# The scan's dt, running sums and exponentials moved from a stage of their own into the scan's block, ahead of its first unit

## The chip, the cores and the metric

The kernel runs on one core of one Trainium2 chip. The metric is the device time of one execution in microseconds. Five engines work in order, each on its own list of instructions, and wait for each other by semaphores: TensorE (PE, with its weight loads PEld), VectorE (DVE), ScalarE (ACT), GpSimd (POOL) and SyncE (SP), which here issues every DMA.

## The reference, cut to what matters

Four layers follow each other: attention, a feed-forward layer, a Mamba2 selective scan, and a routed LoRA layer. The change lies in the scan, whose heads (128) share 8 groups, over 1024 tokens cut into 8 chunks of 128:

```
dt = jnp.clip(jax.nn.softplus(dt + dt_bias), DT_MIN, DT_MAX)   # dt = 128 columns of hidden @ in_proj_w.T
dA = jnp.swapaxes(dtc, 2, 3) * A[None, None, :, None]
cs = jnp.cumsum(dA, axis=-1)                                    # running sums in each chunk
Lmat = jnp.where(tri, jnp.exp(seg), 0.0)                        # seg = cs[l] - cs[s]
decay_states = jnp.exp(cs[..., -1:] - cs)
chunk_decay = jnp.exp(cs[..., -1])
Yoff = jnp.einsum('bclhn,bchpn,bchl->bclhp', Cc, prev, jnp.exp(cs))
```

Everything in these lines up to the exponentials of the sums depends on the tokens alone and not on the group, so it is computed once, ahead of the groups' loop. What each group does is far larger: an input projection of 2304 columns, a convolution of four taps, SiLU, the scan itself, a gate, a norm, and an output projection.

## The kernel before, in words

Each layer is a stage (`nc.Block`) in which every engine runs its own list; at a stage's end all engines meet, semaphores are cleared, and the next stage begins. The scan has two stages.

**The steps' stage** (`mamba_steps_phase`, L977 to L1137) computes what doesn't depend on the group. SP issues eight loads (L1031 to L1036), ACT waits for all eight (`act.wait_ge(loaded, 128)`) and rounds the weights of dt to `w_hi`, DVE makes the rest `w_lo`. PE projects dt for eight token tiles, 96 matmuls of 128 columns (L87 to L89, called from `mm3`: a product in two parts, high times high, high times low, low times high). DVE adds the bias, ACT takes |v|, exp and ln, DVE completes the softplus, clips, and multiplies by A. PE forms the running sums (L1129), and sums after each position and over the chunk (L1135). ACT takes their exponentials (L1064, L1070), DVE splits the sums into three bfloat16 parts (L1110, L1113). SP stores all of it to DRAM: `ecs_scratch` in 16 DMAs (L1040), `par_scratch` (L1044) and `cs_scratch` (L1047), and waits until they have landed.

**The scan's stage** (`mamba_groups_phase`) runs 8 groups of 2 units each (a unit is one batch row of 512 tokens in one group). A unit projects 18 tiles of 128 channels (`proj`, 12 matmuls of 512 columns each): n = 0 is B, 1 is C, 2 to 9 are x, 10 to 17 the gate. The weights of a tile pass SP (`load_w`, a ring of two raw buffers), ACT (`w_high`, a ring of three), POOL (`w_low`, L1490) and PE. A projected tile of n below 10 goes on to ACT (`tap`), DVE (`conv`, three steps, L1792), ACT (`silu`) and PE (`turn`, a transposition). Since there are two banks for projections, `proj(n + 2)` waits for `conv(n)`.

The order on every engine is written out by hand, in a row of calls for one unit, and each row holds the head of the next unit (n = 0 to 9) between the tail of its own. So ahead of the loop stands a row for unit -1 (`row(0, -1, 1)`), of which only the head of unit 0 remains: ten projections, their convolutions and what hangs on them. This row is called the **lead-in** below; it ends where `proj(10)` of unit 0 begins. Ahead of it DVE clears the accumulator of the output (`g.acc`, L2095), and PE waits for that at L2098.

## Time and profile before

| | us |
|---|---|
| median of 3 runs (range) | 3090.55 (3087.25 to 3092.51) |
| the profiled execution | 3089.16 |
| its span, from the first to the last instruction | 3087.4 |
| from the first DMA of the steps' stage (1120.82) to the first projection of the scan (1194.28) | 73.46 |
| the lead-in, to `proj(10)` (1235.07) | 40.79 |

Times in the trace count from the start of the span. PE is busy for 91% of the span. A row of the timeline gives the start, the time that the instruction (or a run of like ones) took, the engine, the line, output and inputs, and in brackets how long the engine had been idle and what released it. Successive matmuls overlap in the rows: the distance from one start to the next is what one costs.

### The profile page before, as it was taken

How to read it: one execution, taken by the hardware profiler on the slowest of the kernel's cores; microseconds unless marked ns; L12 is line 12 of the kernel's file. 1: busy time of each engine (PE TensorE's matmuls, PEld its weight loads, DVE VectorE, ACT ScalarE, POOL GpSimd, SP SyncE). 2: the span in 40 equal slices, each digit the busy share in tenths (PEclk: the TensorE clock that was granted, in tenths of full speed). 3: DMA queues.
4: the chain of work that ended last, by engine and by line, in shares of the span. 5: the costliest groups of instructions: out<-in, count | busy, mean ns of one | idle time of the engine just before them, and what ended most of it. 6: DMA issues, size and time to landing. Idle time of an engine off the chain costs nothing.

```text
span 3087.4 us, 47403 instructions
## 1 busy us (share of the span) xinstructions
PE 2803.3 (91%) x14376; PEld 2195.5 (71%) x14440; DVE 1899.3 (62%) x3658; ACT 1482.6 (48%) x2465; POOL 1073.1 (35%) x872
## 2 busy tenths in 40 slices
PE   7999999999969955999999999999999999999998
PEld 5777777777748744677677777777777777777776
DVE  3655565555644234766766766766666766766786
ACT  2433344333434123565564565565455455456453
POOL 1111121111000001544444544554554554554553
PEclk9999999999979957999999999999999999999998
DMA  3101001001012013222222222222222222222121
GB/s 117 55 28 34 24 27 34 27 27 34 8 55 71 21 50 99 73 67 66 67 70 62 69 68 63 76 60 69 70 70 64 66 70 70 63 67 79 54 83 42
DMA packets 112071, 179.02 MB, mean 58 GB/s; under 512 B 25312, under 2 KB 37456, under 8 KB 111760
## 3 DMA queue, kind: packets, MB, share of 16 engines
q1 hardware_dynamic: 111872, 176.51, 19.7%
q8 instruction: 107, 1.75, 0.2%
q14 instruction: 92, 0.75, 0.1%
HBM read 165.18 MB, written 11.27 MB: 57 GB/s over the span
## 4 chain that ended last, share of the span: by engine, by line
PE 38%; issue 10%; POOL 6%; DVE 6%; ACT 1%; DMA 0%; DVEq 0%; POOLq 0%; another core or an unknown queue 0%; ACTq 0%; SPq 0%
PE scan_ps_a L87 6%; PE scan_ps_a L89 6%; PE scan_ps_a L88 6%; PE scan_ps_r L2153 3%; PE scan_ps_out L87 3%; POOL scan_w_lo L1490 3%; PE scan_ps_out L88 3%; PE scan_ps_out L89 3%; PE scan_ps_r L2165 2%; PE scan_ps_r L2176 2%; PE scan_ps_l L2139 2%; DVE scan_cv L1792 1%; DVE scan_dec L1832 1%; POOL scan_y L1520 1%; PE scan_ps_r L2121 1%
## 5 line engine op out<-in xcount | busy, mean ns | idle before, releaser
L1490 POOL TENSOR_TENSOR scan_w_lo<-scan_w_raw,scan_w_hi 128x512 fp32r<-128x512 f32 x288 | 406.8, 1421 | 509.8 <-ACT scan_w_hi L1586 509.8
L87 PE MATMUL scan_ps_a<-all_xnT_hi,scan_w_hi 128*128 128x512 f32 x1152 | 482.3, 419 | 39.5 <-DVE scan_ones L2096 23.1
L89 PE MATMUL scan_ps_a<-all_xnT_hi,scan_w_lo 128*128 128x512 f32 x1152 | 454.8, 395 | 0.0
L88 PE MATMUL scan_ps_a<-all_xnT_lo,scan_w_hi 128*128 128x512 f32 x1152 | 454.2, 394 | 0.0
L1792 DVE SCALAR_TENSOR_TENSOR scan_cv<-scan_ps_a,scan_conv,scan_cv 128x511 f32<-128x511 f32 (+2 forms) x480 | 358.6, 747 | 154.1 <-ACT scan_cv L1615 142.8
L1832 DVE TENSOR_TENSOR scan_dec<-scan_dec,scan_cbm 128x512 f32<-128x512 f32 x256 | 282.9, 1137 | 26.7 <-ACT scan_dec L1660 26.6
L87 PEld LDWEIGHTS scan_ps_a<-all_xnT_hi,scan_w_hi 128*128 128x128 f32 x1152 | 218.7, 190 | 100.3 <-issue 28.9
L87 PE MATMUL scan_ps_out<-scan_wo_hi,scan_yg_hi 128*128 128x512 f32 x512 | 217.0, 424 | 62.8 <-DVE scan_yg_lo L1889 61.5
L519 ACT ACTIVATE attn_prob<-attn_prob,attn_row_min 128x128 f32<-128x128 f32 (+3 forms) x256 | 144.9, 566 | 259.7 <-DVE attn_row_min L617 256.7
L89 PEld LDWEIGHTS scan_ps_a<-all_xnT_hi,scan_w_lo 128*128 128x128 f32 x1152 | 218.9, 190 | 48.5
L88 PEld LDWEIGHTS scan_ps_a<-all_xnT_lo,scan_w_hi 128*128 128x128 f32 x1152 | 219.1, 190 | 45.3 <-issue 3.8
L1586 ACT ACTIVATE scan_w_hi<-scan_w_raw 128x512 fp32r<-128x512 f32 x288 | 178.7, 626 | 123.2 <-DMA scan_w_raw<-in_m_w_in 90.5
L1615 ACT ACTIVATE scan_cv<-scan_ps_a,scan_conv 128x512 f32<-128x512 f32 x160 | 124.1, 776 | 203.9 <-PE scan_ps_a L89 201.7
L88 PE MATMUL scan_ps_out<-scan_wo_lo,scan_yg_hi 128*128 128x512 f32 x512 | 212.2, 414 | 0.0
L89 PE MATMUL scan_ps_out<-scan_wo_hi,scan_yg_lo 128*128 128x512 f32 x512 | 210.8, 412 | 0.0
L465 POOL TENSOR_TENSOR attn_wo_lo<-attn_wo_raw,attn_wo_hi 128x512 fp32r<-128x512 f32 x32 | 41.0, 1281 | 425.7 <-ACT attn_wo_hi L548 425.7
L1660 ACT ACTIVATE scan_dec<-scan_ps_l 128x512 f32<-128x512 f32 x256 | 145.4, 595 | 65.5 <-PE scan_ps_l L2140 63.1
L87 PEld LDWEIGHTS scan_ps_out<-scan_wo_hi,scan_yg_hi 128*128 128x128 f32 x512 | 102.6, 200 | 97.7 <-issue 69.2
L1512 POOL TENSOR_TENSOR scan_y<-scan_y,scan_ecs 128x1024 f32<-128x1024 f32 x48 | 129.7, 2702 | 120.4 <-DVE scan_ecs L1858 120.4
L753 PE MATMUL attn_ps_o<-attn_probT,attn_val 128*128 128x512 f32 (+3 forms) x512 | 148.4, 432 | 0.7 <-DVE attn_probT L633 0.7
L1668 ACT ACTIVATE scan_yg_hi<-scan_y 128x1024 fp32r<-128x1024 f32 x64 | 67.9, 1060 | 160.5 <-PE scan_ps_out L89 120.1
L2153 PE MATMUL scan_ps_r<-scan_dec,scan_xdt 128*64 128x128 f32 x2048 | 140.3, 279 | 2.8 <-DVE scan_dec L1832 2.8
(305 smaller groups left out, 6511.5 us busy)
## 6 DMA issues: line engine op xcount, KB each, us to landing
scan_w_raw<-in_m_w_in SPq DMA_DIRECT2D x288, 256.0 KB, 2.7
scan_ecs<-ecs_scratch SPq DMA_DIRECT2D x96, 256.0 KB, 4.0
scan_wo_raw<-in_m_w_out SPq DMA_DIRECT2D x64, 256.0 KB, 2.8
attn_wq_raw<-in_w_qk SPq DMA_DIRECT2D x40, 256.0 KB, 2.8
attn_wo_raw<-in_w_o SPq DMA_DIRECT2D x32, 256.0 KB, 2.9
all_acc<-in_w_gate_up SPq DMA_DIRECT2D x24, 256.0 KB, 2.8
val_scratch<-attn_prob SPq DMA_DIRECT2D x16, 256.0 KB, 2.3
attn_val<-val_scratch SPq DMA_DIRECT2D x16, 256.0 KB, 2.6
```

Source lines behind the costliest of these rows:

```text
L87: pe.matmul(out, l_hi, r_hi, start=start, stop=False)
L88: pe.matmul(out, l_hi, r_lo, start=False, stop=False)
L89: return pe.matmul(out, l_lo, r_hi, start=False, stop=stop)
L519: act.activation(prob[:, q, 0:nk], prob[:, q, 0:nk], ACT.Exp, bias=row_min[:, q:q + 1], scale=-1.0, accum_out=row_sum[:, q:q + 1]).then_in ...
L753: mm = pe.matmul(ps_o[:, k * P:SEQ], val[:, b, k, :], probT[:, i % 2, k, k * P:SEQ], start=k == 0, stop=k == QT - 1)
L1490: pool.tensor_tensor(w_lo[n % RING][:, :, :], w_raw[n % RAW][:, :, :], f32(w_hi[n % RING][:, :, :]), ALU.subtract).then_inc(w_lo_done, 1)
L1512: pool.tensor_tensor(y_of(n)[:, :, :], y_of(n)[:, :, :], ecs[:, :, :], ALU.add)\
L1586: act.activation(w_hi[n % RING][:, :, :], w_raw[n % RAW][:, :, :], ACT.Copy)\
L1660: act.activation(dec[:, 4 * q:4 * q + 4, :], ps_l[n % 2][:, :] .rearrange("p (h n) -> p h n", h=4), ACT.Exp).then_inc(l_exp, 1)
L1792: ins = dve.scalar_tensor_tensor(out=cv[n % 2][:, k:SEQ], in0=bank[:, 0:SEQ - k], scalar=conv_sb[:, n, CONV_K - 1 - k:CONV_K - k], in1=cv[ ...
L1832: dve.tensor_tensor(part, part, cbm[:, :].rearrange("p (a n) -> p a n", a=1) .broadcast_to([P, 4, CHUNK]), ALU.mult).then_inc(m_done, 1)
L2153: mm = pe.matmul(bank[k % 2 * MP:(k % 2 + 1) * MP, k // 2 * P:(k // 2 + 1) * P], xdt[:, c, hh * MP:(hh + 1) * MP], dec[:, hh, :], start=Tr ...
```

## The change

The steps' stage is gone. Its work is now part of the lead-in, in the scan's stage, in buffers that the scan uses later: the three `y` buffers hold dt, its exponentials and dt times A; `state` holds the running sums; `dec` and `gate` hold the constants and the bfloat16 parts; `g.acc` holds the parameters for all groups. The weights of dt go through the second raw buffer of the projections and the third slot of `w_hi` and `w_lo`. PE waits only for the constant one (`ones_set`). The clearing of `g.acc` moved from DVE, ahead of the lead-in, to POOL, between the low parts of the weights of tiles 10 and 11, since the parameters in `g.acc` have to be stored first. Dt is handled in two halves of four token tiles, each with its own Abs, Exp and Ln. The first group's parameters are copied inside the chip instead of being read back from DRAM. Every group's constants still go to DRAM and back as before. The rows of the loop and behind it are unchanged.

SP's queue before and now, at the stores. `ecs_scratch`, `par_scratch` and `cs_scratch` are the stores, `scan_w_raw` the weights of a tile, `scan_wo_raw` those of the output projection. Before:

```order
L1040 DMA ecs_scratch<-steps_ecs 8x8x128 x16
L1044 DMA par_scratch<-steps_par 128x8x384
L1047 DMA cs_scratch<-steps_parts 128x3072
L1027 UNCONDITIONAL_BRANCH
L1347 UNCONDITIONAL_BRANCH
L1407 DMA scan_conv<-in_m_conv 128x50
L1357 DMA scan_w_raw0<-in_m_w_in 128x512
L1357 DMA scan_w_raw1<-in_m_w_in 128x512
```

Now, from the weights of tile 5 on:

```order
L1294 DMA scan_w_raw1<-in_m_w_in 128x512
L1268 DMA ecs_scratch<-scan_ecs 8x8x128 x16
L1294 DMA scan_w_raw0<-in_m_w_in 128x512
L1302 DMA scan_wo_raw0<-in_m_w_out 128x512
L1294 DMA scan_w_raw1<-in_m_w_in 128x512
L1279 DMA cs_scratch<-scan_gate 128x3072
L1294 DMA scan_w_raw0<-in_m_w_in 128x512
L1294 DMA scan_w_raw1<-in_m_w_in 128x512
L1274 DMA par_scratch<-all_acc 128x8x384
L1294 DMA scan_w_raw0<-in_m_w_in 128x512
```

The stores stood ahead of all loads of the scan, with a change of stage between; now the sixteen stand between the weights of tiles 5 and 6, and the two large ones ahead of tiles 8 and 10.

ACT's list before, from the first Abs on (`steps_e`, in place, holds the softplus's exponentials) to the first weights of the scan:

```order
L1057 ACTIVATE steps_e<-steps_v 128x1024
L1059 ACT_TABLE_LOAD
L1059 ACTIVATE steps_e<-steps_e 128x1024
L1061 ACT_TABLE_LOAD
L1061 ACTIVATE steps_e<-steps_e 128x1024
L1064 ACT_TABLE_LOAD
L1064 ACTIVATE steps_ecs<-steps_ps_cs0 128x512
```

ACT's list now, from the end of dt's second half (`scan_y1`) to the first weights after `silu(0)` and on to `silu(1)` (`scan_c_ch`):

```order
L1563 ACT_TABLE_LOAD
L1563 ACTIVATE scan_ecs<-scan_ps_out 128x512
L1563 ACTIVATE scan_ecs<-scan_ps_l0 128x512
L1567 ACTIVATE all_acc<-scan_ps_l1 128x4x8x16
L1633 ACT_TABLE_LOAD
L1633 ACTIVATE scan_b_ch<-scan_cv0 128x512
L1585 ACTIVATE scan_w_hi1<-scan_w_raw0 128x512
L1567 ACT_TABLE_LOAD
L1567 ACTIVATE all_acc<-scan_ps_out 128x4x8x16
...
L1633 ACT_TABLE_LOAD
L1633 ACTIVATE scan_c_ch<-scan_cv1 128x512
```

The exponentials of the sums now stand between the SiLUs and weights of the first unit, and the function tables are loaded eight times in the lead-in with dt (twice each for Exp and Ln of the two halves, then Exp, SiLU, Exp, SiLU) instead of three times in the steps' stage and once in the lead-in.

POOL's list now, at the end of the lead-in (before, the last four low parts stood there without the MEMSET):

```order
L1449 TENSOR_TENSOR scan_w_lo0<-scan_w_raw1,scan_w_hi0 128x512
L1449 TENSOR_TENSOR scan_w_lo1<-scan_w_raw0,scan_w_hi1 128x512
L1443 MEMSET all_acc 128x4096
L1449 TENSOR_TENSOR scan_w_lo2<-scan_w_raw1,scan_w_hi2 128x512
L1228 UNCONDITIONAL_BRANCH
```

The clearing stands ahead of the low part of tile 11, and the end of DVE's lead-in waits for it (`acc_clear`).

The diff, cut to its core; of the written-out orders the first lines stand:

```diff
-def mamba_steps_phase(nc, g, m, c_neg_a, c_tri, c_after, c_sel_r, c_sel_l, c_mask, w_dt, dt_bias):
...
-                sp.wait_ge(stored, 32 * (MG + 1))
...
-                act.wait_ge(loaded, 128)
...
+        sel_r = dec[:, :, :].rearrange("p h n -> p (h n)")
+        dt_v, dt_e, dt_a = y
+        cs_sum = state[:, :].rearrange("p (c l) -> p c l", c=TT)
...
+        sum_bank = [ps_l[1], ps_out, ps_l[0], ps_l[1]]
+        dt_hi, dt_lo = w_hi[RING - 1], w_lo[RING - 1]
...
+                    def load_dt_w():
+                        sp.dma_start(w_raw[1][:, :, :], start.dt_w).then_inc(dt_w_loaded, 16)
...
+                    def store_ecs():
+                        sp.wait_ge(ecs_done, 2)
+                        for k in range(2 * MG):
+                            at = k // 2 * GHM + k % 2
+                            sp.dma_start(m.ecs_dram[k // 2, :, k % 2].rearrange("c t l -> t c l"),
+                                         ecs[at:k // 2 * GHM + GHM:2, :, :]).then_inc(ecs_stored, 16)
...
+                    if ahead:
+                        load_first(); load_dt_w(); load_bias(); load_w(b + 1, 0); load_consts(); load_w(b + 1, 1)
+                        load_conv(b + 1); load_tri(); load_w(b + 1, 2); load_w(b + 1, 3); load_w(b + 1, 4)
+                        load_w(b + 1, 5); store_ecs(); load_w(b + 1, 6); load_wo(b + 1, 0); load_w(b + 1, 7)
+                        store_cs(); load_w(b + 1, 8); load_w(b + 1, 9); store_par(); load_w(b + 1, 10)
...
+                    def clear_acc():
+                        pool.wait_ge(par_stored, 16)
+                        pool.wait_ge(first_par, 1)
+                        pool.memset(g.acc[:, :, :], 0.0).then_inc(acc_clear, 1)
...
+                        w_low(b + 1, 5); w_low(b + 1, 6); w_low(b + 1, 7); w_low(b + 1, 8); w_low(b + 1, 9)
...
+                    def dt_w_high():
+                        act.wait_ge(dt_w_loaded, 16)
+                        act.activation(dt_hi[:, :, :], w_raw[1][:, :, :], ACT.Copy).then_inc(dt_hi_done, 1)
...
+                    def exp_cs(n):
+                        act.wait_ge(cs_taken, n + 1)
+                        act.activation(ecs[:, side(n), :], by_tile(cs_bank[n]), ACT.Exp).then_inc(ecs_done, 1)
...
+                    if ahead:
+                        dt_w_high(); dt_abs(0); dt_exp(0); dt_log(0); w_high(b + 1, 0); dt_abs(1); w_high(b + 1, 1)
+                        dt_exp(1); dt_log(1); w_high(b + 1, 2); tap(b + 1, 0); w_high(b + 1, 3); exp_cs(0); exp_cs(1)
+                        exp_sums(0); silu(b + 1, 0); w_high(b + 1, 4); exp_sums(1); tap(b + 1, 1); w_high(b + 1, 5)
+                        tap(b + 1, 2); take_b(b + 1); exp_sums(2); exp_sums(3); silu(b + 1, 1); tap(b + 1, 3)
+                        w_high(b + 1, 6); silu(b + 1, 2); tap(b + 1, 4); silu(b + 1, 3); w_high(b + 1, 7)
...
+                    def dt_w_low():
+                        dve.wait_ge(dt_hi_done, 1)
+                        dve.tensor_tensor(dt_lo[:, :, :], w_raw[1][:, :, :], f32(dt_hi[:, :, :]), ALU.subtract)\
+                           .then_inc(dt_lo_done, 1)
...
+                    def split_cs(n):
+                        if n == 0:
+                            dve.wait_ge(cs_taken, 2)
+                        else:
+                            dve.wait_ge(part_step, n)
+                        if n % 2 == 0:
+                            dve.tensor_copy(parts[:, :, n // 2, :], cs_sum[:, :, :]).then_inc(part_step, 1)
+                        else:
+                            dve.tensor_tensor(cs_sum[:, :, :], cs_sum[:, :, :], parts[:, :, n // 2, :], ALU.subtract)\
+                               .then_inc(part_step, 1)
...
+                    def first_is_done():
...
+                        dve.wait_ge(acc_clear, 1)
+                        dve.sem_inc(par_loaded, 16 * NPAR_LOADS)
...
+                    if ahead:
+                        dt_w_low(); add_dt_bias(0); softplus(0); clip_dt(0); add_dt_bias(1); times_a(0); copy_consts()
+                        keep_first_dt(0); keep_dt(0); softplus(1); clip_dt(1); times_a(1); keep_first_dt(1)
+                        take_cs(0); take_cs(1); conv(b + 1, 0); split_cs(0); keep_dt(1); split_cs(1); split_cs(2)
+                        split_cs(3); split_cs(4); conv(b + 1, 1); conv(b + 1, 2); conv(b + 1, 3); conv(b + 1, 4)
...
-                dve.memset(g.acc[:, :, :], 0.0).then_inc(acc_clear, 1)
-                dve.memset(ones[:, :], 1.0).then_inc(acc_clear, 1)
-                dve.wait_ge(acc_clear, 2)
+                dve.memset(ones[:, :], 1.0).then_inc(ones_set, 1)
+                dve.memset(ones_mat, 1.0).then_inc(ones_set, 1)
...
+                    def project_dt(n):
+                        pe.wait_ge(dt_lo_done, 1)
+                        for k in range(n * HALF, (n + 1) * HALF):
+                            rows, at = slice(k * P, (k + 1) * P), k % HALF * MH
+                            for c in range(HT):
+                                mm = mm3(pe, ps_l[n][:, at:at + MH], g.xnT_hi[:, c, rows], g.xnT_lo[:, c, rows],
+                                         dt_hi[:, c, :], dt_lo[:, c, :], c == 0, c == HT - 1)
+                        mm.then_inc(dt_mm, 1)
...
+                    if ahead:
+                        project_dt(0); project_dt(1); proj(b + 1, 0, ps_a[0]); sum_dt_a(0); cumulate(0)
+                        proj(b + 1, 1, ps_a[1]); cumulate(1); sum_dt_a(1); turn(b + 1, 0, ps_r[1])
+                        conv_took(b + 1, 0); proj(b + 1, 2, ps_a[0]); sum_dt_a(2); sum_dt_a(3)
+                        conv_took(b + 1, 1); proj(b + 1, 3, ps_a[1]); conv_took(b + 1, 2); proj(b + 1, 4, ps_a[0])
+                        turn(b + 1, 2, ps_r[2]); btok_took(b + 1); turn(b + 1, 3, ps_r[1])
+                        conv_took(b + 1, 3); proj(b + 1, 5, ps_a[1]); banks_taken()
...
-                pe.wait_ge(acc_clear, 2)
+                pe.wait_ge(ones_set, 2)
```

## Rows read from the trace of the kernel before

**Rows 1.** The page: busy us of each engine, share of the span, instructions

```profile
PE 2803.3 (91%) x14376; PEld 2195.5 (71%) x14440; DVE 1899.3 (62%) x3658; ACT 1482.6 (48%) x2465; POOL 1073.1 (35%) x872
```

**Rows 2.** Windows: stretch, its length, busy us (instructions), PEclk, DMA share, GB/s

```profile
1120.80:1131.76 10.96, 0.00 (x1) 0.00 (x1) 0.91 (x3) 0.63 (x1) 0.00 (x0) 0.50 0.61 161
1131.76:1152.50 20.74, 20.74 (x96) 20.55 (x96) 2.38 (x5) 0.00 (x0) 0.00 (x0) 0.50 0.00 1
1152.50:1163.20 10.70, 0.01 (x1) 0.04 (x1) 4.58 (x7) 7.02 (x6) 0.00 (x0) 0.50 0.00 0
1163.20:1172.40 9.20, 7.95 (x24) 5.16 (x24) 5.92 (x7) 3.59 (x6) 0.00 (x0) 0.72 0.06 14
1172.40:1188.60 16.20, 0.00 (x0) 0.00 (x0) 0.00 (x0) 0.00 (x0) 0.00 (x0) 0.59 0.49 170
1188.60:1194.28 5.68, 0.00 (x0) 0.00 (x1) 3.48 (x2) 1.26 (x2) 1.64 (x3) 0.50 0.33 97
1194.28:1235.07 40.79, 35.91 (x149) 27.81 (x149) 23.02 (x32) 22.88 (x36) 13.63 (x11) 0.90 0.36 103
```

**Rows 3.** Timeline of SP: start, us, line, DMA, count

```profile
1120.82 0.34 SPq L1031 DMA_DIRECT2D steps_w_raw<-in_m_w_in  x1
1121.21 0.42 SPq L1032 DMA_DIRECT2D steps_bias<-in_m_dt_bias  x1
...
1168.33 11.67 SPq L1040 DMA_DIRECT2D ecs_scratch<-steps_ecs  x16
```

**Rows 4.** DMA issues: count, KB each, median us to landing

```profile
scan_w_raw<-in_m_w_in SPq DMA_DIRECT2D x288, 256.0 KB, 2.7
```

**Rows 5.** Timeline of ACT

```profile
1130.35 0.63 ACT L1054 ACTIVATE steps_w_hi<-steps_w_raw 128x512 fp32r<-128x512 f32 x1 [11.07 <-DMA steps_mask<-in_m_c_mask]
...
1154.34 1.28 ACT L1059 ACT_TABLE_LOAD   x1
1155.63 1.06 ACT L1059 ACTIVATE steps_e<-steps_e 128x1024 f32<-128x1024 f32 x1
```

**Rows 6.** Timeline of DVE

```profile
1131.01 0.69 DVE L1077 TENSOR_TENSOR steps_w_lo<-steps_w_raw,steps_w_hi 128x512 fp32r<-128x512 f32 x1 [9.93 <-ACT steps_w_hi L1054]
...
1190.73 3.47 DVE L2095 MEMSET all_acc<- 128x4096 f32 x1 [18.36 <-issue]
...
1211.00 2.32 DVE L1792 SCALAR_TENSOR_TENSOR scan_cv<-scan_ps_a,scan_conv,scan_cv 128x511 f32<-128x511 f32 x3 [5.39 <-ACT scan_cv L1615]
```

**Rows 7.** Timeline of PE

```profile
1194.28 0.79 PE L87 MATMUL scan_ps_a<-all_xnT_hi,scan_w_hi 128*128 128x512 f32 x1 [23.13 <-DVE scan_ones L2096]
...
1198.28 0.63 PE L87 MATMUL scan_ps_a<-all_xnT_hi,scan_w_hi 128*128 128x512 f32 x1
1198.71 0.57 PE L88 MATMUL scan_ps_a<-all_xnT_lo,scan_w_hi 128*128 128x512 f32 x1
1199.12 0.39 PE L89 MATMUL scan_ps_a<-all_xnT_hi,scan_w_lo 128*128 128x512 f32 x1
1199.35 0.39 PE L87 MATMUL scan_ps_a<-all_xnT_hi,scan_w_hi 128*128 128x512 f32 x1
...
1205.16 0.63 PE L2121 MATMUL scan_ps_r<-all_ident,scan_b_ch 128*128 128x128 f32 x4 [2.90 <-ACT scan_b_ch L1634]
...
1217.31 0.47 PE L87 MATMUL scan_ps_a<-all_xnT_hi,scan_w_hi 128*128 128x512 f32 x1
...
1235.07 0.49 PE L87 MATMUL scan_ps_a<-all_xnT_hi,scan_w_hi 128*128 128x512 f32 x1
...
1238.62 0.58 PE L87 MATMUL scan_ps_a<-all_xnT_hi,scan_w_hi 128*128 128x512 f32 x1
```

**Rows 8.** POOL by line: count, busy us, mean ns of one, idle before

```profile
L1490 POOL TENSOR_TENSOR scan_w_lo<-scan_w_raw,scan_w_hi 128x512 fp32r<-128x512 f32 x288 | 406.8, 1421 | 509.8 <-ACT scan_w_hi L1586 509.8
...
L143 POOL MEMSET norm_half<- 128x8 f32 x3 | 0.3, 104 | 259.8 <-POOLq L82 259.5 <-POOLq L2484 0.3
...
L1568 POOL MEMSET scan_half<- 128x1 f32 x1 | 0.1, 99 | 78.2 <-POOLq L82 78.2
```

More of the change, by code:

```diff
@@ L1140, in mamba_groups_phase @@
-def mamba_groups_phase(nc, g, m, end, w_in, conv, d_chan, norm_w, w_out):
+def mamba_groups_phase(nc, g, m, start, end, w_in, conv, d_chan, norm_w, w_out):
     with ExitStack() as st:
@@ L1350, in row, with load_bias @@
                 def row(i, b, there, last=False):
+                    ahead = b < 0
+                    def load_dt_w():
+                        sp.dma_start(w_raw[1][:, :, :], start.dt_w).then_inc(dt_w_loaded, 16)
+                    def load_bias():
+                        sp.dma_start(bias, start.dt_bias.rearrange("(a n) -> a n", a=1).broadcast_to([P, MH]))\
+                          .then_inc(bias_loaded, 16)
+                        sp.dma_start(neg_a, start.neg_a).then_inc(bias_loaded, 16)
@@ new lines, in load_tri, with load_consts @@
+                    def load_tri():
+                        sp.dma_start(tri, start.tri).then_inc(tri_loaded, 16)
+                        sp.dma_start(after_tri, start.after).then_inc(tri_loaded, 16)
+                    def load_consts():
+                        sp.dma_start(sel_r[0:SEL_ROWS, :], start.sel_r).then_inc(sel_loaded, 16)
+                        sp.dma_start(sel_l[0:SEL_ROWS, :], start.sel_l).then_inc(sel_loaded, 16)
+                        sp.dma_start(mask_raw, start.mask).then_inc(sel_loaded, 16)
@@ L1355, in load_w @@
                         group = ds(i + u // BATCH, 1)
+                        if ahead and n == 1:
+                            sp.wait_ge(dt_lo_done, 1)
                         sp.wait_ge(w_lo_done, upto(i, NW, u, n - RAW + 1))
@@ L1581, in w_high @@
                             return
+                        if ahead and n == RING - 1:
+                            act.wait_ge(dt_mm, 2)
                         act.wait_ge(w_loaded[n % RAW], i * (16 * BATCH * (NW // RAW)) + u * (16 * (NW // RAW))
@@ L2399, in mamba_phase @@
             ident_bf = p.sb("ident_bf", [P, P], BF16)
[L2401 to L2402 removed]
+        class Start:
+            neg_a, tri, after, sel_r, sel_l, mask, dt_w = c_neg_a, c_tri, c_after, c_sel_r, c_sel_l, c_mask, w_in[0]
+        Start.dt_bias = dt_bias
+        mamba_groups_phase(nc, g, Shared, Start, end, w_in[1:].rearrange("(g n) p k c -> g n p k c", g=MG), conv, d_chan, norm_w, w_out)
 def mamba_layouts(in_proj_w, conv_w, conv_b, dt_bias, d_skip, norm_w, out_proj_w):
```

331 lines of the change are left out of this document (181 added, 150 removed).

## The prediction

> **What bounds the kernel now.** The first view is the page: PE is busy for 91% of the span [rows 1], so work on other engines is worth something only where PE waits for it. The second view finds such a place: cut into windows, the stretch from 1120.8 to 1194.3 us gives PE 28.7 busy us of 73.5 [rows 2]. Of the six windows ahead of the lead-in PE has work in two only: the projection of dt (20.74 us) and the running sums (7.95 us). The reader is to see three kinds of idle time. Ahead of the projection PE waits for weights; between projection and sums it waits for the softplus on ACT and DVE; and from 1172.4 to 1194.3, 21.9 us, PE has nothing, since the stores are issued and land, the stage changes, the first weights of the scan are loaded, and DVE clears the accumulator. The third view, the timelines, names the releasers: ACT's first step waited for the last of eight loads (11.07 us idle, the mask) [rows 5], and PE's first projection of the scan for DVE's clearing [rows 6, 7]. Nothing overlaps here, so every microsecond of this stretch is on the path; what replaces it decides.
>
> **Part 1: the start, -6.0 us.** SP's first DMA of the block is at 1120.82, and an issue takes 0.39 us [rows 3]. The weights of dt now stand third, so they are issued at about 1121.6 and land 2.7 us later [rows 4]; ACT's rounding (0.63) [rows 5] and DVE's subtraction (0.69) [rows 6] end at 1125.7. Before, PE began at 1131.76 [rows 2], because ACT waited for all loads. The matrices that follow (bias, A, triangles) are needed 10 us later.
>
> **Part 2: the projection of dt, 0.** Its 96 matmuls are the same, and the granted clock was 0.50 through all 20.74 us and in the window ahead of it [rows 2]: the level of 1.2 GHz. I keep that; it ends at 1146.5 instead of 1152.5.
>
> **Part 3: what stood between, -41.8 us.** From 1152.5 to 1194.28 is 41.8 us [rows 2]. Now `proj(0)` stands right behind the projection of dt. Its weights are ready: they are loaded by 1126, ACT rounds them after the first half's exponentials, near 1142, and POOL's low part takes 1.4 us more [rows 8].
>
> **Part 4: what the lead-in gains in length, +5.8 us.** The lead-in before took 40.8 us to `proj(10)` [rows 7]. Now the same engines hold the sums, the exponentials and the stores as well. I walk it from t = 0 at `proj(0)`, each step with the row of before.
>
> `proj(0)`: low clock for about 4.2 us as before (a matmul each 0.43 us up to 1198.7, 0.23 us after) [rows 7], then full: 4.7 us. Running sums and sums after: their 12 matmuls took 7.95 us at a mean clock of 0.72 [rows 2], so 5.7 us at full level (an estimate from that row); about half of it lies before `turn(0)`. With `proj(1)` (12 x 0.23) the second running sum ends at t = 10.2. DVE's second copy (0.7) and `conv(0)` (2.32) [rows 6] end at 13.3. Meanwhile ACT does two exponentials and a table load (0.6, 0.6, and 1.28 for the load) [rows 5]; `silu(0)` ends at 14.0, and `turn(0)` starts at 14.1. Before it started 10.9 us after `proj(0)` [rows 7]: +3.2.
>
> PE has then idled for about 3 us, as before (2.90) [rows 7], so `proj(2)` costs 4.4 us, until 18.9. The other two sums lie beside DVE, which is later: it splits the running sums between `conv(0)` and `conv(1)`. Its window of before holds two copies and the five split steps in 5.92 us [rows 2], so 4.5 for the split, and 0.4 for keeping dt. `conv(1)` ends at 13.3 + 4.9 + 2.3 = 20.6, `proj(3)` and `proj(4)` at 26.2.
>
> The sixteen stores on SP start when the second exponential of the sums is done, t = 11.6, and hold SP for 11.67 us [rows 3]. The weights of tile 6 are behind them: issued at 23.2, landed at 25.9. ACT takes them (0.6) ahead of `silu(2)`, `tap(4)` and `silu(3)` (about 0.6 to 0.8 each), so `turn(3)` and with it `proj(5)` come at 28.9, against 23.0 before (1217.31 less 1194.28) [rows 7]: +5.9. From `proj(5)` to `proj(10)` both are paced by the same circle of projection, tap, convolution and SiLU: 17.8 us before [rows 7], 17.7 by the walk. The two large stores moved 2.3 MB in the window before 1188.6 (0.49 of the DMA) [rows 2]; behind them the weights of tiles 8 and 10 still land several us before ACT reaches them. `proj(10)` stands at t = 46.6, +5.8.
>
> **Part 5: the clearing on POOL, 0.** No row shows a large clearing on POOL. From below: the small ones differ by 5 ns for 7 columns [rows 8], 0.7 ns a column, 2.9 us for 4096. From above: eight low parts of 512 columns, 8 x 1.42 = 11.4 us [rows 8]. I take 3.5 us, the same clearing on DVE [rows 6], since it is nearest in kind and the small rows agree. It is behind the low part of tile 10, which ends at about 45.3 by the walk (weights behind `par_scratch`, rounded after `silu(7)`); the low part of tile 11 then ends at 50.2. `proj(11)` started 3.55 us after `proj(10)` before [rows 7], so it wants that part at 50.1: covered just so. At 11.4 us the cover is gone and 7.9 us are added. DVE's last wait of the lead-in is for this clearing too; behind it wait the first copy and the weighing of unit 0, which DVE reaches later than PE's `proj(11)`.
>
> **The sum.** -6.0 - 41.8 + 5.8 = -42.0. The walk leaves out the hops from engine to engine (1131.70 to 1131.76 from DVE to PE, 0.06) [rows 2, 6]; some fifteen on the path make 1.0. So -41.0: the profiled execution goes from 3089.16 to 3048.2, and the median, which stands 1.4 above it, to 3049.5. The units behind the lead-in run in an unchanged order, shifted as a whole.
>
> **Bounds of part 4.** If all inserted work were hidden, it would cost 0: 3043.7. If nothing of ACT's and DVE's dt work overlapped, the softplus and sums windows of before (10.70 + 9.20) [rows 2] would stay on the path: 41.0 - (19.9 - 5.8) = 26.9 gained, 3063.7.
>
> The trace has 1.28 us for a table load, and the exponential starts 0.01 us behind it (1154.34, 1155.63) [rows 5]. The Trainium skill (ScalarE: Activation LUTs, "What ACT_TABLE_LOAD costs") speaks against the change here: it has a switch cost a drain of about 1.38 us on top, 2.66 in all. Six loads fall between `proj(0)` and `silu(1)`; by the page up to 6 x 1.38 = 8.3 us would be added, 3057.8. By that row there is no drain to see, and the sum goes by the row.
>
> **The rivals.**
> *The clock rises in the projection of dt.* In the block PE idles only 4.9 us ahead of it now, not 10.96 [rows 2]. At full level a matmul costs 0.23 against 0.43 [rows 7], so 20.7 us would be 11.1, 9.6 less: 3039.9. Against it: the row of 20.74 us stayed at 0.50 for its whole length, with PE never idle in it [rows 2]. The Trainium skill (TensorE: Matmul & The Clock Gate, "What you observe") has sustained matmuls of 128 columns raise the clock to its full level; by that rule this rival would hold, and before it should have held as well, which the row denies.
> *The in-order queues bind.* ACT was busy 22.88 us of the lead-in's 40.79 [rows 2], and gets some 13 us more after `proj(0)`; a SiLU behind a load behind sixteen stores stops PE, and each gap may bring the low clock back, as the one of 2.90 us did [rows 7]. Nothing overlapping gives 3063.7; with low clock in four more projections (12 x 0.2 x about 0.8 each), 3071.
> *Slower: the clearing on POOL.* If it costs by the column as the small row of eight does in whole (104 / 8 = 13 ns a column) [rows 8], it takes 53 us. The low part of tile 11 would end at t = 99.7, 49.6 us later than wanted: 3099. It turns the change into a loss from about 44.5 us on. The difference of the two small rows speaks against it.
> *No change.* The lists show the work moved and the stage gone, so an equal time needs a stall of 41 us that nothing in the rows has; I leave it 2 in 100.
>
> **How the numbers follow.** The forecast, with its own range of 3043 to 3058, has 0.69, the clock 0.08, the queues 0.17, the clearing 0.04, no change 0.02. The range of 8 in 10 takes in the clock's rival at the low end and part of the queues' at the high end: 3039 to 3064. A measurement of this kernel can tell about 0.2% (6 us) from no change: faster 0.94, within 0.02, slower 0.04.
>
> **What would show it.** In the profile after: dt's first matmul some 5 us after the block's first DMA, at clock 0.50; `proj(0)` directly behind the 96th; `turn(0)` about 14 and `proj(5)` about 29 us later, with ACT released there by the weights of tile 6; POOL's clearing at 3 to 4 us, and `proj(11)` not released by POOL; `proj(10)` near 1193; the rows behind it as before. A clearing above 10 us, PE gaps above 5 us in the lead-in, or a projection of dt that runs at 2.4 GHz would make the number wrong, and a different pace of the loop's units the whole argument.

## The result, and the profile after

The changed kernel takes 3050.13 us in the median of four runs (3048.25 to 3056.03), the kernel before 3090.56 (3087.25 to 3092.51): a ratio of 0.9877, with a 95% interval of 0.986 to 0.9894, or 40.4 us less. The prediction said 3049.5. The profiled execution took 3048.25 us, its span is 3046.5.

The times below are counted from the block's first DMA, since the stage ahead of it ends at another moment in every run (1120.82 before, 1122.85 after). From there to `proj(10)` it was 114.25 us before (1235.07 less 1120.82) [rows 3, 7] and is 72.94 now: 41.3 less. The rest, from `proj(10)` to the span's end, is 1852.3 us before and 1850.7 now.

The page's busy row after, and windows over the three new stretches (length, busy us and instructions of PE, PEld, DVE, ACT, POOL, then PEclk, DMA share, GB/s):

```profile
PE 2802.9 (92%) x14440; PEld 2192.5 (72%) x14440; DVE 1895.2 (62%) x3662; ACT 1483.4 (49%) x2472; POOL 1076.6 (35%) x873
```

```profile
1122.85:1128.15 5.30, 0.00 (x0) 0.03 (x1) 0.92 (x3) 0.63 (x1) 0.10 (x1) 0.50 0.56 126
1128.15:1148.66 20.51, 20.51 (x96) 20.51 (x97) 2.78 (x3) 4.97 (x6) 1.27 (x1) 0.50 0.34 94
1148.66:1195.79 47.13, 40.69 (x174) 30.41 (x174) 38.04 (x53) 34.10 (x50) 14.86 (x11) 0.94 0.41 125
```

They answer to [rows 1] and [rows 2]. Over the whole span no engine's busy time moved by more than 4.1 us, so what went is in the main PE's waiting. Its idle time from the block's first DMA to `proj(10)` was 49.6 us (114.25 less the busy 20.74 + 7.95 + 35.91 and a few hundredths) and is 11.8 now (72.94 less 61.2). The difference, 37.9, and 3.4 us less of busy PE (64.6 against 61.2: sums and lead-in at a mean clock of 0.94 now, 0.72 and 0.90 before) make the 41.3.

SP's timeline after, which answers to [rows 3] (start, us, line, DMA, count):

```profile
1122.85 0.34 SPq L1261 DMA_DIRECT2D scan_d<-in_m_d_chan  x1
...
1123.71 0.42 SPq L1244 DMA_DIRECT2D scan_w_raw<-in_m_w_in  x1
...
1161.21 11.67 SPq L1268 DMA_DIRECT2D ecs_scratch<-scan_ecs  x16
1172.92 0.44 SPq L1294 DMA_DIRECT2D scan_w_raw<-in_m_w_in  x1
```

ACT's, which answers to [rows 5]:

```profile
1126.65 0.63 ACT L1547 ACTIVATE scan_w_hi<-scan_w_raw 128x512 fp32r<-128x512 f32 x1 [5.34 <-DMA scan_w_raw<-in_m_w_in]
...
1140.11 1.28 ACT L1555 ACT_TABLE_LOAD   x1
1141.40 0.63 ACT L1555 ACTIVATE scan_y<-scan_y 128x512 f32<-128x512 f32 x1
...
1175.44 0.63 ACT L1585 ACTIVATE scan_w_hi<-scan_w_raw 128x512 fp32r<-128x512 f32 x1 [0.82 <-DMA scan_w_raw<-in_m_w_in]
```

PE's, which answers to [rows 7] (the number in brackets is the idle time before, and what ended it):

```profile
1128.15 0.45 PE L87 MATMUL scan_ps_l<-scan_w_hi,all_xnT_hi 128*128 128x128 f32 x1 [7.47 <-DVE scan_w_lo L1793]
...
1148.66 0.73 PE L87 MATMUL scan_ps_a<-all_xnT_hi,scan_w_hi 128*128 128x512 f32 x1
...
1150.90 0.55 PE L89 MATMUL scan_ps_a<-all_xnT_hi,scan_w_lo 128*128 128x512 f32 x1
1151.29 0.40 PE L87 MATMUL scan_ps_a<-all_xnT_hi,scan_w_hi 128*128 128x512 f32 x1
...
1158.69 1.13 PE L2217 MATMUL scan_ps_l<-scan_gate,scan_y 128*128 128x128 f32 x8 [1.37 <-issue]
...
1163.66 0.66 PE L2255 MATMUL scan_ps_r<-all_ident,scan_b_ch 128*128 128x128 f32 x4 [2.50 <-ACT scan_b_ch L1633]
...
1178.12 0.63 PE L2255 MATMUL scan_ps_r<-all_ident,scan_xs 128*128 128x128 f32 x4 [0.82 <-ACT scan_xs L1633]
1178.51 0.47 PE L87 MATMUL scan_ps_a<-all_xnT_hi,scan_w_hi 128*128 128x512 f32 x1
...
1195.79 0.48 PE L87 MATMUL scan_ps_a<-all_xnT_hi,scan_w_hi 128*128 128x512 f32 x1
...
1199.46 0.50 PE L87 MATMUL scan_ps_a<-all_xnT_hi,scan_w_hi 128*128 128x512 f32 x1
```

The reader sees, in order: dt's first matmul 5.30 us after the first DMA; `proj(0)` directly behind the 96th; its matmuls a step of 0.43 us apart up to 1151.3 and 0.23 after; the second running sum, late by 1.37 us; `turn(0)`, `turn(3)` with `proj(5)` behind it, `proj(10)` and `proj(11)`.

DVE's and POOL's timelines hold what was not foreseen. DVE, the clipping and the multiplication by A, first and second half, and one step of the split of the running sums:

```profile
1144.74 1.40 DVE L1809 TENSOR_SCALAR scan_y<-scan_y 128x512 f32<-128x512 f32 x1
...
1149.58 0.68 DVE L1818 TENSOR_TENSOR scan_y<-scan_y,scan_gate 128x512 f32<-128x512 f32 x1
...
1155.49 1.42 DVE L1809 TENSOR_SCALAR scan_y<-scan_y 128x512 f32<-128x512 f32 x1
1156.95 1.64 DVE L1818 TENSOR_TENSOR scan_y<-scan_y,scan_gate 128x512 f32<-128x512 f32 x1
...
1164.87 1.65 DVE L1839 CAST scan_gate<-scan_state 128x1024 bf16<-128x1024 f32 x1
```

The same step of the split in the kernel before, in a stage in which POOL had no work:

```profile
1169.69 0.69 DVE L1110 CAST steps_parts<-steps_cs 128x1024 bf16<-128x1024 f32 x1
```

POOL:

```profile
1144.58 1.27 POOL L1449 TENSOR_TENSOR scan_w_lo<-scan_w_raw,scan_w_hi 128x512 fp32r<-128x512 f32 x1 [21.63 <-ACT scan_w_hi L1585]
...
1155.34 2.70 POOL L1449 TENSOR_TENSOR scan_w_lo<-scan_w_raw,scan_w_hi 128x512 fp32r<-128x512 f32 x2 [2.79 <-ACT scan_w_hi L1585]
...
1164.21 1.77 POOL L1449 TENSOR_TENSOR scan_w_lo<-scan_w_raw,scan_w_hi 128x512 fp32r<-128x512 f32 x1 [6.17 <-ACT scan_w_hi L1585]
...
1194.63 3.54 POOL L1443 MEMSET all_acc<- 128x4096 f32 x1
1198.12 2.53 POOL L1449 TENSOR_TENSOR scan_w_lo<-scan_w_raw,scan_w_hi 128x512 fp32r<-128x512 f32 x2
```

The same multiplication takes 0.68 us for the first half and 1.64 for the second, and the step of the split 1.65 instead of 0.69. The four slow rows (both clippings, the second multiplication and the step of the split) each lie beside a low part on POOL.

### The profile page after: what moved, and what is told of

The parts are those of the page before. It is cut to its first block, busy times and chain, and to the rows that moved or that the text cites. A ratio compares the mean times of both kernels' runs of the same rounds, so it can differ in the third digit from the quotient of the medians.

```text
span 3046.5 us, 47442 instructions
## 1 busy us (share of the span) xinstructions
PE 2802.9 (92%) x14440; PEld 2192.5 (72%) x14440; DVE 1895.2 (62%) x3662; ACT 1483.4 (49%) x2472; POOL 1076.6 (35%) x873
## 4 chain that ended last, share of the span: by engine, by line
PE 39%; issue 10%; DVE 6%; POOL 6%; ACT 1%; SPq 0%; DMA 0%; DVEq 0%; POOLq 0%; ACTq 0%
PE scan_ps_a L87 6%; PE scan_ps_a L89 6%; PE scan_ps_a L88 6%; PE scan_ps_r L2287 4%; PE scan_ps_out L87 3%; PE scan_ps_out L88 3%; PE scan_ps_out L89 3%; POOL scan_w_lo L1449 2%; PE scan_ps_r L2299 2%; PE scan_ps_r L2310 2%; PE scan_ps_l L2273 2%; DVE scan_cv L1877 1%; PE scan_ps_l L2274 1%; DVE scan_dec L1920 1%; POOL scan_y L1479 1%
## 5 line engine op out<-in xcount | busy, mean ns | idle before, releaser
L87 PE MATMUL scan_ps_a<-all_xnT_hi,scan_w_hi 128*128 128x512 f32 x1152 | 481.2, 418 | 16.2 <-issue 13.7
```

Source lines behind the costliest of these rows:

```text
L87: pe.matmul(out, l_hi, r_hi, start=start, stop=False)
```

## The experiments

Whole times of one kernel differ by 5 us and more from run to run, most of it outside the place of the change: of each pair of units the second takes about 116 or about 118.5 us, in no relation to the edits (in the trace after, between ACT's copies of B, one for each unit, at 1278.18 and 1388.28 lie 110.1 us, and to the next at 1504.21 115.9). So the small experiments are read in the trace, from the block's first DMA on; the ratio of whole times to the kernel before stands beside it.

| kernel | dt's first matmul | proj(0) | proj(10) | whole time to before (95%) |
|---|---|---|---|---|
| before | 10.94 | 73.46 | 114.25 | 1 |
| dt's weights first | 4.14 | 66.67 | 107.08 | 0.9984 (0.9974 to 0.9993) |
| clearing earlier | 11.39 | 73.77 | 114.19 | 1.0011 (1.0002 to 1.0021) |
| stores on two queues | 11.39 | 69.40 | 110.22 | 0.9995 (0.9985 to 1.0004) |
| after | 5.30 | 25.81 | 72.94 | 0.9877 (0.986 to 0.9894) |
| empty stage | | 25.67 | 73.29 | 0.9877 (0.986 to 0.9893) |
| clearing twice | | 25.70 | 73.02 | 0.9881 (0.9864 to 0.9897) |
| stores spread | | 25.74 | 72.77 | 0.9882 (0.9865 to 0.9899) |
| proj(0) between dt's halves | | 15.46 | 73.29 | 0.9879 (0.9862 to 0.9896) |
| POOL held back | | 25.77 | 72.27 | 0.9864 (0.9843 to 0.9884) |
| proj(0) first | 9.97 | 4.84 | 68.99 | 0.986 (0.9838 to 0.9883) |
| both of these | 9.91 | 4.92 | 69.27 | 0.9856 (0.984 to 0.9873) |
| and tile 0 finished early | 9.82 | 4.83 | 69.47 | 0.9867 (0.985 to 0.9883) |
| and the stores spread | | 4.80 | 67.11 | 0.9873 (0.9854 to 0.9892) |

### Parts of the gain, on the kernel before

**The start alone.** dt's weights get a semaphore of their own:

```diff
-                sp.dma_start(w_raw[:, :, :], w_dt).then_inc(loaded, 16)
+                sp.dma_start(w_raw[:, :, :], w_dt).then_inc(w_here, 16)
...
-                act.wait_ge(loaded, 128)
+                act.wait_ge(w_here, 16)
```

> Kernel before, with one part of the change: the weights of dt have a semaphore of their own, and ACT's rounding waits for that load alone, not for all eight. Theory: the start was late because of the wait for the last of the loads, so dt's first matmul comes about 4 us after the block's first DMA instead of 10.94, and proj(10) 7.0 us earlier by the trace (114.25 becomes 107.3 us after the block's first DMA). Rival: the eight transfers share the DMA engines, so that the weights land late too; then under 2 us are gained.

SP's first DMA and PE's first matmul of dt:

```profile
1127.96 0.34 SPq L1032 DMA_DIRECT2D steps_w_raw<-in_m_w_in  x1
```

```profile
1132.10 0.47 PE L87 MATMUL steps_ps_dt<-steps_w_hi,all_xnT_hi 128*128 128x128 f32 x1 [6.31 <-DVE steps_w_lo L1078]
```

4.14 us instead of 10.94, and `proj(10)` 7.2 us earlier. The wait for the last of eight loads was the cause of the late start; the transfers do not hold the weights up. The whole time fell by 0.16%, 4.9 us.

**The clearing alone.** DVE clears in the idle time of the steps' stage:

```diff
+                dve.memset(g.acc[:, :, :], 0.0)
...
-                dve.memset(g.acc[:, :, :], 0.0).then_inc(acc_clear, 1)
-                dve.wait_ge(acc_clear, 2)
+                dve.wait_ge(acc_clear, 1)
```

> Kernel before, with one edit: DVE clears the accumulator while it waits for the first loads of the steps' stage, instead of at the start of the scan's block. The releaser's row said that proj(0) waited for DVE's 3.47 us of clearing. Theory: the first weights of the scan, rounded and split, end only 0.3 us ahead of it (1193.99 against 1194.28), so the clearing hid behind them and 0.2 to 0.3 us are gained. Rival (the releaser taken at its word): about 3.4 us are gained, 110.8 us from the block's first DMA to proj(10) instead of 114.25.

DVE's clearing in its new place, and PE's first matmul of `proj(0)`:

```profile
1123.19 3.47 DVE L1076 MEMSET all_acc<- 128x4096 f32 x1 [0.80 <-issue]
```

```profile
1195.89 0.76 PE L87 MATMUL scan_ps_a<-all_xnT_hi,scan_w_hi 128*128 128x512 f32 x1 [23.35 <-POOL scan_w_lo L1491]
```

`proj(0)` is where it was (73.77 against 73.46; counted from dt's first matmul, 62.38 against 62.52); only the name of its releaser changed, from DVE's `ones` [rows 7] to POOL's low part. The releaser that a row shows is the last of several, here by 0.3 us; what taking it away is worth is the distance to the next one, not its own length. The whole time is 0.1% longer, for which the trace has no place in the edit.

**The stores' issue alone.** Half of the sixteen go out on ACT's queue:

```diff
-                for h in range(2 * MG):
+                for h in range(MG):
...
+                act.wait_ge(ecs_done, 2)
+                for h in range(MG, 2 * MG):
...
+                    act.dma_start(m.ecs_dram[h // 2, :, h % 2].rearrange("c t l -> t c l"),
```

> Kernel before, with eight of the sixteen stores of the exponentials issued on ACT's queue instead of SP's, so that the 11.67 us of issue are halved. Theory: in the stage of its own SP's issuing stands on the path (PE idles 21.9 us from the sums to proj(0)), so about 5.5 us are gained: proj(10) comes 108.7 us after the block's first DMA instead of 114.25. Rival: the stage's end waits for the 2.3 MB to land and not for their issue; then under 2 us are gained.

SP's timeline, the kernel before first, then the experiment:

```profile
1180.58 0.57 SPq L1047 DMA_DIRECT2D cs_scratch<-steps_parts  x1
1188.86 0.34 SPq L1407 DMA_DIRECT2D scan_conv<-in_m_conv  x1
```

```profile
1169.85 5.93 SPq L1040 DMA_DIRECT2D ecs_scratch<-steps_ecs  x8
...
1176.36 0.79 SPq L1047 DMA_DIRECT2D cs_scratch<-steps_parts  x1
1185.88 0.34 SPq L1412 DMA_DIRECT2D scan_conv<-in_m_conv  x1
```

`proj(0)` and `proj(10)` come 4.0 us earlier, not 5.5: between the two expectations. (Counted from dt's first matmul, which came 0.45 us later in this run, it is 4.5.) The issue was on the path, but so was the landing behind it: from the store of the parts to the next block's first DMA lie 8.28 us before and 9.52 here, where ACT's queue was still issuing. The whole time does not show it (0.9995).

**A stage change alone**, put into the kernel after:

```diff
+        with ExitStack() as gap:
+            q = Room(nc, gap, "gap")
...
+                    dve.memset(tick[:, :], 0.0).then_inc(ticked, 1)
...
+                    sp.wait_ge(ticked, 1)
```

> Kernel after, with an empty stage (one memset of a column on DVE, one wait of SP) put ahead of the scan's block: the price of a stage change by itself. Theory: 1.5 to 2 us, so that of the 41 us gained the change of stage is a small part. Rival: a stage change is itself the large cost, 5 us or more.

All engines around it (the last work of the stage ahead, the empty stage, the block's first DMA):

```profile
1122.20 0.69 DVE L198 TENSOR_TENSOR all_xnT_lo<-norm_ps_tr,all_xnT_hi 128x512 fp32r<-128x512 f32 x1 [0.49 <-ACT all_xnT_hi L235]
1123.79 0.06 DVE L2559 MEMSET gap_tick<- 128x1 f32 x1 [0.89 <-PEq L82]
1124.65 0.34 SPq L1261 DMA_DIRECT2D scan_d<-in_m_d_chan  x1
```

From DVE's end to the first DMA it is 1.76 us here and 0.82 in the kernel after (1122.03 to 1122.85): an empty stage costs 0.9 us, about half of what was expected. So the border of the old stage is a small part of the 41.3 us; the large part is its chain of steps and stores, which ran with PE empty.

### Parts of the new lead-in, on the kernel after

**POOL's cover.** The clearing twice, with a wait between:

```diff
                         pool.memset(g.acc[:, :, :], 0.0).then_inc(acc_clear, 1)
+                        pool.wait_ge(acc_clear, 1)
+                        pool.memset(g.acc[:, :, :], 0.0).then_inc(acc_clear, 1)
```

> Kernel after, with POOL's clearing of the accumulator done twice. Theory: POOL's low parts of tiles 11 and 12 stand behind it and the first one ended just as proj(11) began, so a second 3.54 us has no cover: proj(11) starts 3.4 to 3.6 us later after proj(10) (7.1 us instead of 3.67), and is released by POOL. Rival: there is slack, and less than 1 us shows.

PE's first matmul of `proj(11)`:

```profile
1200.51 0.51 PE L87 MATMUL scan_ps_a<-all_xnT_hi,scan_w_hi 128*128 128x512 f32 x1 [3.37 <-POOL scan_w_lo L1451]
```

7.24 us behind `proj(10)`, against 3.67: 3.57 more, the whole second clearing. The first one lies in a gap that it just fills. By the next unit the price has grown: ACT's copy of B there comes 161.16 us after the block's first DMA instead of 155.33. No run shows what adds the rest.

**The stores ahead of tile 6.**

```diff
-                        load_w(b + 1, 5); store_ecs(); load_w(b + 1, 6); load_wo(b + 1, 0); load_w(b + 1, 7)
-                        store_cs(); load_w(b + 1, 8); load_w(b + 1, 9); store_par(); load_w(b + 1, 10)
+                        load_w(b + 1, 5); store_ecs(0); load_w(b + 1, 6); store_ecs(1); load_wo(b + 1, 0); load_w(b + 1, 7)
+                        store_cs(); store_ecs(2); load_w(b + 1, 8); store_ecs(3); load_w(b + 1, 9); store_par(); load_w(b + 1, 10)
```

> Kernel after, with the sixteen stores issued in four pieces of four, the loads of tiles 6, 7 and 8 between the pieces. Theory: the weights of tile 6 are released from behind 11.67 us of issuing, ACT's 0.82 us wait for them goes, and proj(5) comes about 0.8 us earlier (29.85 us after proj(0) becomes 29.0); by proj(10) 0 to 1 us of it is left. Rival: the step is paced by the SiLU and the tap, and nothing changes; or a later load now lands late and proj(8) to proj(10) lose 1 us or more.

ACT's rounding of tile 6, and PE at `turn(3)`:

```profile
1170.05 0.62 ACT L1585 ACTIVATE scan_w_hi<-scan_w_raw 128x512 fp32r<-128x512 f32 x1
```

```profile
1173.54 0.63 PE L2255 MATMUL scan_ps_r<-all_ident,scan_xs 128*128 128x128 f32 x4 [1.04 <-ACT scan_xs L1633]
```

ACT's wait is gone, and PE waits for `silu(3)` all the same, 1.04 us instead of 0.82; `proj(5)` stands 29.74 us behind `proj(0)`, against 29.85. The rival holds. On ACT `silu(3)` stands behind `tap(4)`, which now waits for `proj(4)` (ACT idle for 0.91 us), and `conv(3)` ends only 0.27 us ahead of `silu(3)` (1172.51, 1172.78). Both hang on `proj(3)`, and DVE, not SP, brings that late: `proj(3)` waits for the bank that `conv(1)` reads (PE idle for 0.40 us, 0.41 in the kernel after), and `conv(1)` stands behind DVE's splitting of the running sums.

**What sets the clock.** On PE `proj(0)` moves between dt's halves, and ACT rounds its weights earlier:

```diff
-                        project_dt(0); project_dt(1); proj(b + 1, 0, ps_a[0]); sum_dt_a(0); cumulate(0)
+                        project_dt(0); proj(b + 1, 0, ps_a[0]); project_dt(1); sum_dt_a(0); cumulate(0)
```

> Kernel after, with proj(0) moved between the two halves of dt's projection on PE, and ACT's rounding of its weights moved ahead of dt's first softplus. It asks what brings the clock up. Theory: the clock follows the kind of work; proj(0)'s wide matmuls of 512 columns raise it, and the second half of dt's projection (10.25 us at clock 0.50) then runs with the full level for most of it: up to 4 us are gained, at proj(1). Rival: the clock falls back or stays at 0.50 in the second half, and PE reaches proj(1) within 0.5 us of the time it did. By either, POOL's low part of tile 0 no longer lies beside DVE's clipping of the first half, which took 1.40 us there; if POOL's work slows DVE, it takes about 0.4 us now.

Windows over `proj(0)` and over dt's second half, then PE's next instruction:

```profile
1139.77:1144.90 5.13, 5.13 (x15) 4.02 (x15) 0.69 (x1) 4.04 (x5) 0.00 (x0) 0.53 0.00 0
1144.90:1150.35 5.45, 5.38 (x49) 5.24 (x47) 1.12 (x2) 0.42 (x1) 0.00 (x0) 1.00 0.00 0
```

```profile
1151.78 2.04 PE L2231 MATMUL scan_ps_l<-scan_y,scan_gate 128*128 128x512 f32 x2 [1.50 <-DVE scan_y L1818]
```

The clock's part of the theory holds: behind `proj(0)` dt's 48 matmuls ran at the full level, in 5.5 us instead of 10.25. But `proj(1)` came at 30.70 instead of 31.50, and `proj(10)` not at all earlier (73.29): the gain only brought dt's second half back to where it had been with `proj(0)` behind it, and everything behind waits for that half's softplus. DVE's clipping of the first half, no longer beside POOL, took 0.43 us instead of 1.40.

**POOL beside DVE.**

```diff
-                        w_low(b + 1, 0); w_low(b + 1, 1); w_low(b + 1, 2); w_low(b + 1, 3); w_low(b + 1, 4)
+                        w_low(b + 1, 0); w_low(b + 1, 1); pool.wait_ge(dt_a_done, 2)
+                        w_low(b + 1, 2); w_low(b + 1, 3); w_low(b + 1, 4)
```

> Kernel after, with POOL's low part of tile 2 held back until DVE has multiplied both halves of dt by A, so that POOL is idle beside the second half's clipping and multiplication. Theory: DVE's small operations are slowed by POOL's low parts beside them (1.42 and 1.64 us, against 0.68 for the same multiplication of the first half); alone they take 0.4 and 0.7 us, the 1.37 us that PE waits ahead of the second running sum go, and turn(0) comes about 1.3 us earlier (15.0 us after proj(0) becomes 13.7). Rival: DVE's times do not change, since they are set by what it reads (PSUM or the number of planes), and the delay of POOL costs 0 to 2 us.

DVE, the same two steps of the second half as above:

```profile
1153.44 0.43 DVE L1810 TENSOR_SCALAR scan_y<-scan_y 128x512 f32<-128x512 f32 x1
1153.90 0.69 DVE L1819 TENSOR_TENSOR scan_y<-scan_y,scan_gate 128x512 f32<-128x512 f32 x1
```

0.43 and 0.69 instead of 1.42 and 1.64, and no idle PE ahead of the second running sum: POOL was the cause of these two. The step of the split, which this edit leaves beside a low part, took 1.65 us again. But `turn(0)` came 0.65 us earlier (14.35 behind `proj(0)`, not 13.7), and so did `proj(10)` (72.27). In this run `proj(0)` kept the low clock longer, so that `proj(1)` began 6.62 us behind it instead of 5.69, and that put a floor under the sum. The other three runs with this order on PE (empty stage, clearing twice, stores spread) have 6.25 to 6.72, so the 5.69 of the kernel after is the early one.

### Versions that the experiments point to

**`proj(0)` first**, on PE, and its weights first on SP and ACT:

```diff
-                        project_dt(0); project_dt(1); proj(b + 1, 0, ps_a[0]); sum_dt_a(0); cumulate(0)
+                        proj(b + 1, 0, ps_a[0]); project_dt(0); project_dt(1); sum_dt_a(0); cumulate(0)
```

> Kernel after, with proj(0) moved ahead of both halves of dt's projection on PE, its weights loaded and rounded first; the two DMAs of load_first go behind the others. Theory, from the run with proj(0) between the halves, where dt's second half ran at the full level (a matmul each 0.112 us): proj(0)'s wide matmuls raise the clock once, 5.0 us at the low level, and all 96 matmuls of dt then take 10.7 instead of 20.5 us. dt's second half is ready 21 us after the block's first DMA instead of 25.8, the second running sum starts at 31 instead of 35.8, and proj(10) at about 68.2 instead of 72.9: 4 to 5 us gained, about 0.9985 of the kernel after. Rival: the clock falls back among the narrow matmuls, dt ends at 25 us or later and nothing is gained or 1 us lost.

Windows over `proj(0)` and over all of dt's projection:

```profile
1127.88:1132.95 5.07, 5.07 (x12) 4.01 (x13) 0.41 (x1) 0.00 (x0) 0.00 (x0) 0.51 1.02 295
1132.95:1143.85 10.90, 10.89 (x97) 10.70 (x96) 0.69 (x1) 4.46 (x5) 0.00 (x0) 1.00 0.02 8
```

All 96 ran at the full level, in 10.9 us instead of 20.51; dt's second half is there at 20.8 instead of 25.8, the second running sum starts at 31.6 instead of 35.8, and `proj(10)` stands at 68.99: 3.95 us gained. It stays gained: ACT's copy of B in the next unit comes at 151.0 us instead of 155.3.

**With POOL held back too** (the edit shown above).

> The kernel with proj(0) first, and POOL's low part of tile 2 held back until DVE has multiplied both halves of dt by A. Theory: the two edits stand in different places and add up, another 0.6 to 1.3 us, proj(10) at about 67.4. Rival: with dt ready sooner, DVE's operations of the second half fall beside other low parts, or ACT's tap becomes the bound, and the second edit adds under 0.3 us.

`turn(0)` came another 2.0 us earlier (34.58 against 36.57), `proj(10)` 0.3 later. The rival's result with another cause: ACT now waited 1.81 us for the weights of tile 6, PE idled 1.12 and 0.82 ahead of `turn(2)` and `turn(3)`, and `proj(5)` took 4.43 us at a mean granted clock of 0.61 instead of 2.85 us at 1.00.

**With tile 0 finished beside dt's projection** (`tap(0)`, `conv(0)`, `silu(0)` ahead of the first softplus, `turn(0)` behind dt):

```diff
-                        dt_w_low(); add_dt_bias(0);
+                        dt_w_low(); conv(b + 1, 0); add_dt_bias(0);
```

> The kernel of both edits, with the first tile finished in the idle time of ACT and DVE beside dt's projection: tap(0), conv(0), silu(0) ahead of the first softplus, turn(0) behind dt's second half. Theory: DVE's chain (copies of the running sums, conv(0), the split, conv(1) to conv(3)) paces the lead-in behind the second running sum, not SP's stores; conv(0)'s 2.31 us leave it, and ACT saves one or two table loads of 1.28, so proj(10) comes another 2 to 3 us earlier, at about 65. Rival: SP's sixteen stores, or the weights behind them, bind once DVE is shorter, and less than 1 us is gained.

ACT, the rounding of tiles 4 and 6:

```profile
1158.45 0.63 ACT L1586 ACTIVATE scan_w_hi<-scan_w_raw 128x512 fp32r<-128x512 f32 x1 [2.58 <-DMA scan_w_raw<-in_m_w_in]
...
1170.95 0.63 ACT L1586 ACTIVATE scan_w_hi<-scan_w_raw 128x512 fp32r<-128x512 f32 x1 [2.20 <-DMA scan_w_raw<-in_m_w_in]
```

`proj(3)` is earlier (39.9 against 43.7 with `proj(0)` first alone), `proj(10)` is not (69.47). With a shorter chain on DVE the weights of tile 6, behind the sixteen stores, became the bound: they were issued at 1168.03, PE idled 1.48 and 0.82 us ahead of `turn(2)` and `turn(3)`, and `proj(5)` then took 4.27 us at a mean granted clock of 0.64. The wait for tile 4 is of another kind. Its weights were issued ahead of the stores, at 1154.16, when POOL's held-back low part of tile 2 had freed their buffer; and this wait was not on the path, since `conv(1)` started directly behind DVE's split (1160.96), with its tap done.

**With the stores spread as well**, and ACT's rounding of tile 4 behind the second exponential of the sums.

> The kernel with proj(0) first, POOL's low part of tile 2 held back and the first tile finished early, with the sixteen stores in four pieces (the weights of tiles 6 to 9 between them), and ACT's rounding of tile 4 behind the second exponential of the sums, not ahead of it. In the kernel with the stores in one piece ACT waited 2.20 us for the weights of tile 6 and 2.58 for those of tile 4. Theory: with DVE's chain shorter, the weights behind the sixteen stores have become the bound, which they were not in the kernel after; both waits go, proj(6) comes 2 to 3 us earlier (55.07 us after the block's first DMA becomes 52 to 53), and proj(10) stands at 66.5 to 67.5 instead of 69.47. Rival: something else is late (the tap, POOL's low parts), and proj(10) moves by less than 0.7 us.

PE's `proj(10)`:

```profile
1188.78 0.48 PE L87 MATMUL scan_ps_a<-all_xnT_hi,scan_w_hi 128*128 128x512 f32 x1
```

67.11 us, and `proj(6)` at 52.68: both within the theory's numbers. Spreading the stores gave 0.2 us on the kernel after and 2.4 here (with the move of tile 4's rounding; 1.4 of it is `proj(5)`, at the full level again), so it is worth something only where SP binds. This is the shortest lead-in of all, 5.8 us under the kernel after. At ACT's copy of B in the next unit the four versions stand at 150.96, 153.03, 151.34 and 149.85 us, against 155.33 in the kernel after, so the gains are kept up to there, but for `proj(0)` first with POOL held back, which keeps 2.3 of its 3.7 us. In whole times the four versions (ratios 0.9856 to 0.9873) do not stand apart from the kernel after (0.9877, 0.986 to 0.9894); that they are faster is shown up to that copy alone.

## Why the prediction came out as it did

**Part 1 (-6.0):** -5.64. The start shown by the first experiment; the landing took 2.92 us, not 2.7, and hops the rest.

**Part 2 (0):** 20.51 us at clock 0.50, as kept. The rival that the clock rises had its price right (11.1 us at full level; 10.9 measured where it did rise) and its condition wrong: less idle time ahead of the projection did nothing (7.47 us in the kernel after, 6.31 with dt's weights first, 0.50 both times), `proj(0)` ahead of it did. By the rule that was cited from the Trainium skill (TensorE: Matmul & The Clock Gate, "What you observe") the level would have risen in the kernel after as well; there it stayed at 0.50 for 96 matmuls, so the measurement decides against it here.

**Part 3 (-41.8):** `proj(0)` stands directly behind the 96th matmul, as said. Three pieces of those 41.8 us have a price by experiment: the issue of the stores was on the path (4.0 us for half of it), an empty stage is 0.9, and the clearing, for which the prediction let PE wait, is worth none. No run prices the others (the softplus, the landing of the stores, the first weights); the windows of before show that PE had no work there [rows 2].

**Part 4 (+5.8, and 1.0 for hops):** +6.3. The sum is close, the steps less so:

| from proj(0) | said | measured |
|---|---|---|
| turn(0) | 14.1 | 15.00 |
| proj(5) | 28.9 | 29.85 |
| proj(10) | 46.6, with hops 47.6 | 47.13 |
| proj(11) | 50.1 | 50.80 |

Two steps failed. First, the walk took DVE's steps at their lengths beside an idle POOL, and so put no wait ahead of the second running sum. Beside POOL's low parts the clipping took 1.42 instead of 0.43 us and the multiplication 1.64 instead of 0.69, and PE idled 1.37 us there; holding POOL back removed all of it. The split lost another 0.96 us in the same way (1.65 instead of 0.69), ahead of `conv(1)`; no run took that away. So `proj(4)` ended 27.9 us behind `proj(0)`, not 26.2. Second, the walk released `turn(3)` and `proj(5)` by the weights of tile 6 behind the sixteen stores, 2.7 us behind the end of `proj(4)`. ACT did wait there, 0.82 us, as the list of signs asked, but without that wait `proj(5)` moved by 0.1 us: DVE's chain through `conv(1)` to `proj(3)` and `proj(4)` sets it, 2.0 us behind that end. A wait that is seen is not yet a wait that binds.

What lies on the other side made the sum close. `proj(0)` left the low clock 2.6 us after its start, not 4.2 (1151.29 less 1148.66), which the other runs of this order did not repeat; the second failed step counted 0.7 us too many; and the hops were allowed for with 1.0. That the median lies within 0.6 us of the forecast is therefore in part luck, and the four executions alone are 7.8 us apart.

The drain at table loads that was weighed added nothing: a load took 1.28 us, with the activation 0.01 behind it (1140.11, 1141.40), so the 3057.8 that would follow from a drain is not what came.

**Part 5 (0):** the clearing on POOL took 3.54 us (3.5 said), and `proj(11)` followed `proj(10)` after 3.67 us (3.55 before). That the cover was just enough is shown by doing it twice. The slower rival, 53 us, is out.

**The end:** from `proj(10)` on 1.6 us less, no more than units differ by themselves, and the block's first DMA 2.0 us later; the two cancel to within 0.4.
